# Batch 0 of a cross-attention and mixture-of-experts kernel projected from unsplit fp32 operands, with its weight splits moved out of the head into slots 1 to 7

## Chip, cores and metric

The kernel runs on one core of one Trainium2 chip. The metric is the device time of one execution in microseconds (us), lower is better. Five engines with a queue each work side by side and meet at semaphores: TensorE (PE, matmuls), VectorE (DVE), ScalarE (ACT), GpSimd (POOL) and SyncE (SP, which here only starts DMAs).

## The reference

Eight batches of 128 tokens, width 256. Each batch is normalised, attends to its own 128 context rows and to itself (256 keys, 16 query heads in 4 groups that share a key/value head, head width 128, RMS norm and rotary positions on queries and keys), is projected back and added; then a layer norm and an 8-expert feed-forward part with top-2 gating.

```python
def xattn(draft, context, Wq, Wk, Wv, Wo, ...):     # 8 batches, fp32
    q = rms_norm((draft @ Wq.T).reshape(b, 128, 16, 128), q_norm_w)
    kv_in = concatenate([context, draft], axis=1)   # 256 keys
    k = rms_norm((kv_in @ Wk.T).reshape(b, 256, 4, 128), k_norm_w)
    v = (kv_in @ Wv.T).reshape(b, 256, 4, 128)
    q, k = rope(q, draft_pos), rope(k, all_pos)
    probs = softmax(q @ k.T / sqrt(128))
    return (probs @ v).reshape(b, 128, 2048) @ Wo.T
x = x + xattn(layernorm(x), ctx, ...)
x = x + experts_top2(layernorm(x), router_w, down_w, up_w)
```

## The kernel before

The work is cut in 32 groups (8 batches by 4 key/value heads). A slot is the work of one group `g` = 4b + s: scores, softmax and transposes of the group itself, the projected queries of group g + 1, the attention values and output projection of group g - 1, and one of four key/value projections of the next batch (`kv_unit`). Slots 0 to 8 and the last ones are written out, the others are a loop of eight. On each engine the order is fixed by hand in the function `slot` of that engine, and semaphores tie the engines together.

Numbers are fp32 and are split for the matmul: `hi` is the value rounded to fp32r, `lo` is the rest, and one product is three fp32r matmuls (`three`: hi x lo, lo x hi, hi x hi). Everything that feeds a matmul is split by one ScalarE copy (hi, e.g. `split_w`, `q_high`, `p_high`, `att_high`) and one VectorE or GpSimd subtraction (lo, e.g. `q_low`, `p_low`, `att_low`, `w_lo_pool`). The ten weight tiles of 512 KB (`wK`, `wV`, four `wQ`, four `wO`) go through five buffers `w_raw` and are split once: four by the start of slot 0, the others in slots 0 to 3.

The head (all before slot 0) makes the sine and cosine tables, normalises batch 0, projects its keys, values and first queries, rotates and transposes them. `keep_busy` is a string of transposes of the identity matrix whose result nobody reads. A rotated product takes one VectorE multiplication by the tables (`k_products`, `q_products`) and an addition of halves (`rotate`), which in the slots is GpSimd's. Squares for the RMS norm come from ScalarE after the multiplication, since they overwrite the PSUM bank.

In a slot ScalarE does: four exponentials (each waits for the bias `sbias` that VectorE makes from the score maxima), copies for keys, attention and values, `q_squares`, `q_high`, `p_high` 0, `k_squares` in slots with s < 2, `p_high` 1. VectorE ends its slot with `q_low` (which lets TensorE start the next scores), `p_low` 0 and `p_low` 1, and only then takes the maxima of the next group.

Of the kernel before, what the change touches and what calls it, by code (L numbers as in the profile page):

```python
# [45 lines left out]
def xattn_ffn(nc, x_d, ctxT_d, pos_d, w_d, norm_d, ffn_in_d, up_d, freq_d, out_d):  # L46
# [22 lines left out]
    with ExitStack() as ctx:  # L69
# [38 lines left out]
        x2, xn2, x_out = (later_tokens[:, i, :] for i in range(3))  # L108
        bn6 = sb("bn6", [P, 2, 6])
# [6 lines left out]
        ctx_raw = sb("ctx_raw", [P, DT, P])  # L116
        cT_hi = sb("cT_hi", [P, DT, P], F32R)
# [33 lines left out]
        x2T = sb("x2T", [P, DT, P])  # L151
        lmax = sb("lmax", [P, 1])
# [45 lines left out]
        s_xTps, s_xThi, s_xTlo = sem("xT_in_psum"), sem("xT_hi_made"), sem("xT_lo_made")  # L198
        s_chi, s_clo = sem("ctx_hi_made"), sem("ctx_lo_made")
# [16 lines left out]
        s_att, s_ahi, s_alo = sem("att_in_psum"), sem("att_hi_made"), sem("att_lo_made")  # L216
        s_wo = sem("projected")
# [72 lines left out]
        def _(sp):  # L290
            def load_ctx(r):
                sp.dma_start(ctx_raw[:, :, :], ctx_rows[r, :].rearrange("p (t n) -> p t n", t=DT)).then_inc(s_ctx, 16)

            def load_w(c):
                sp.dma_start(raw(c), w_d[c]).then_inc(s_w[c], 16)
# [13 lines left out]
            sp.dma_start(x_ln[:, :], x_rows[P:2 * P, :]).then_inc(s_xln, 16)
            sp.wait_ge(s_chi, KV)  # L310
            sp.wait_ge(s_clo, KV)
            load_ctx(slice(P, 2 * P))

            split_by = ((s_wlo_dve, 1), (s_wlo_pool, 1), (s_wlo_dve, 2), (s_wlo_pool, 2), (s_wlo_dve, 4))
            for c, (split, count) in zip(w_order[RAW:], split_by):
                sp.wait_ge(split, count)
                load_w(c)

            def step(g, b):
# [12 lines left out]
                if b + 2 < B:  # L332
                    sp.wait_ge(s_chi, g + 2 * KV)
                    sp.wait_ge(s_clo, g + 2 * KV)
                    load_ctx(rows(2))
# [4 lines left out]
            for b in range(2):  # L340
                step(KV * b, b)
# [8 lines left out]
        def _(pool):  # L350
# [77 lines left out]
            def k_norm(u):  # L428
# [43 lines left out]
            def slot(g, n):  # L472
# [854 lines left out]
```

## Time and profile before

| | |
|---|---|
| time, median of 3 runs | 338.14 us (337.51 to 339.35) |
| profiled execution: time / span | 338.13 us / 336.4 us |
| PE, DVE, ACT, POOL busy | 92%, 85%, 72%, 69% of the span |
| start of the scores of groups 0, 1, 2, 3 | 30.72, 39.99, 52.60, 61.99 us |
| start of the scores of groups 4, 5, 6 | 70.99, 79.59, 87.98 us |
| mean granted TensorE clock | 0.984 of full |

The span is the time from the first to the last instruction; the execution is 1.7 us longer. Starts of scores mark the slots. From about 50 us to 280 us TensorE is busy all the time; before it, not.

### The profile page before, as it was taken

How to read it: one execution, taken by the hardware profiler on the slowest of the kernel's cores; microseconds unless marked ns; L12 is line 12 of the kernel's file. 1: busy time of each engine (PE TensorE's matmuls, PEld its weight loads, DVE VectorE, ACT ScalarE, POOL GpSimd, SP SyncE). 2: the span in 40 equal slices, each digit the busy share in tenths (PEclk: the TensorE clock that was granted, in tenths of full speed). 3: DMA queues.
4: the chain of work that ended last, by engine and by line, in shares of the span. 5: the costliest groups of instructions: out<-in, count | busy, mean ns of one | idle time of the engine just before them, and what ended most of it. 6: DMA issues, size and time to landing. Idle time of an engine off the chain costs nothing.

```text
span 336.4 us, 6673 instructions
## 1 busy us (share of the span) xinstructions
PE 311.1 (92%) x1960; PEld 271.0 (81%) x1960; DVE 287.4 (85%) x623; ACT 242.2 (72%) x876; POOL 232.3 (69%) x351
## 2 busy tenths in 40 slices
PE   7568679999999999999999999999999999989984
PEld 6447468888888898888888898889888888777872
DVE  4699969888988998899989998899889988978763
ACT  3559867877877878777776787788877777667631
POOL 5779999878886677847884788677785786335300
PEclk9699998999999999999999999999999999999999
DMA  4930130000100010001000010001000000001001
GB/s 138 352 112 30 50 109 0 2 1 16 33 3 0 17 50 0 3 11 52 2 0 3 17 47 0 0 16 47 0 0 0 32 2 0 2 1 34 0 0 33
DMA packets 6794, 10.19 MB, mean 30 GB/s; under 512 B 1008, under 2 KB 5488, under 8 KB 6768
## 3 DMA queue, kind: packets, MB, share of 16 engines
q1 hardware_dynamic: 6768, 9.88, 8.9%
q8 instruction: 12, 0.20, 0.2%
q14 instruction: 14, 0.11, 0.1%
HBM read 8.83 MB, written 1.05 MB: 29 GB/s over the span
## 4 chain that ended last, share of the span: by engine, by line
PE 76%; DVE 9%; POOL 7%; ACT 4%; issue 3%; DMA 1%; SPq 0%; DVEq 0%; POOLq 0%; ACTq 0%
PE ps_pT L1048 7%; PE ps_tr L1048 7%; PE ps_o L1043 5%; PE ps_s L1043 4%; PE ps_s L1045 4%; PE ps_s L1044 4%; PE ps_o L1045 4%; PE ps_o L1044 4%; PE ps_q L1043 4%; PE ps_q L1045 4%; PE ps_q L1044 4%; PE ps_pT L1045 4%; PE ps_pT L1044 4%; PE ps_pT L1043 4%; PE ps_kv L1045 3%; PE ps_kv L1044 3%
## 5 line engine op out<-in xcount | busy, mean ns | idle before, releaser
L630 ACT ACTIVATE probs<-ps_s,sbias,qscale 128x256 f32<-128x256 f32 x124 | 68.7, 562 | 39.7 <-DVE sbias L827 39.7
L698 DVE TENSOR_TENSOR pT_lo<-ps_pT,pT_hi 128x512 fp32r<-128x512 f32 x64 | 43.8, 685 | 8.1 <-ACT pT_hi L515 7.8
L252 POOL TENSOR_TENSOR qrot<-qprod 128x256 f32<-128x256 f32 x31 | 22.8, 737 | 38.3 <-DVE qprod L727 38.0
L515 ACT ACTIVATE pT_hi<-ps_pT 128x512 fp32r<-128x512 f32 x64 | 38.2, 598 | 9.9 <-PE ps_pT L1048 9.9
L1048 PE MATMUL ps_pT<-ident,probs 128*128 128x128 f32 x256 | 38.8, 274 | 4.8 <-DVE probs L854 3.3
L727 DVE TENSOR_TENSOR qprod<-ps_q,q_tab 128x1024 f32<-128x1024 f32 x32 | 39.0, 1220 | 2.4 <-PE ps_q L1045 1.5
L1043 PE MATMUL ps_s<-kT_lo,qT_hi 128*128 128x256 f32 x128 | 38.7, 302 | 1.7 <-DVE qT_lo L698 1.6
L820 DVE TENSOR_REDUCE ps_o<-ps_s 128x2 f32<-128x512 f32 x62 | 40.0, 688 | 0.0
L1043 PE MATMUL ps_o<-w_lo,aT_hi 128*128 128x256 f32 x128 | 39.7, 310 | 0.0
L1048 PEld LDWEIGHTS ps_pT<-ident,probs 128*128 128x128 f32 x256 | 30.4, 140 | 11.5 <-DVE probs L854 5.2
L442 POOL TENSOR_TENSOR probs<-probs,rsums_pool 128x512 f32<-128x512 f32 x31 | 32.9, 1060 | 6.4 <-DVE rsums_pool L1000 6.4
L1045 PE MATMUL ps_o<-w_hi,aT_hi 128*128 128x256 f32 x128 | 36.6, 286 | 0.0
L1044 PE MATMUL ps_o<-w_hi,aT_lo 128*128 128x256 f32 x128 | 36.5, 285 | 0.0
L1045 PE MATMUL ps_s<-kT_hi,qT_hi 128*128 128x256 f32 x128 | 36.1, 282 | 0.0
L1044 PE MATMUL ps_s<-kT_hi,qT_lo 128*128 128x256 f32 x128 | 36.0, 281 | 0.0
L406 POOL TENSOR_TENSOR qscale<-qve,neg_half 128x4 f32<-128x4 f32 x32 | 34.1, 1066 | 2.5
L532 ACT ACTIVATE ps_q<-ps_q 128x128 f32<-128x128 f32 x128 | 35.4, 280 | 0.0
L698 DVE TENSOR_TENSOR qT_lo<-ps_tr,qT_hi 128x512 fp32r<-128x512 f32 x31 | 21.4, 690 | 16.3 <-ACT qT_hi L515 15.6
L1043 PE MATMUL ps_q<-w_lo,xT_hi 128*128 128x512 f32 x64 | 26.2, 409 | 1.0 <-POOL w_lo L383 0.8
L1043 PEld LDWEIGHTS ps_o<-w_lo,aT_hi 128*128 128x128 f32 x128 | 24.7, 193 | 2.3 <-DVE aT_lo L698 1.1
L1043 PEld LDWEIGHTS ps_s<-kT_lo,qT_hi 128*128 128x128 f32 x128 | 24.3, 190 | 2.1 <-issue 1.8
L1045 PE MATMUL ps_q<-w_hi,xT_hi 128*128 128x512 f32 x64 | 25.3, 396 | 0.0
(190 smaller groups left out, 998.7 us busy)
## 6 DMA issues: line engine op xcount, KB each, us to landing
w_raw<-in_weights SPq DMA_DIRECT2D x10, 512.0 KB, 4.7
x_ln<-in_x SPq DMA_DIRECT2D x8, 128.0 KB, 2.1
ctx_raw<-in_ctxT SPq DMA_DIRECT2D x8, 128.0 KB, 2.1
x_res<-in_x SPq DMA_DIRECT2D x8, 128.0 KB, 2.1
out<-later_tokens SPq DMA_DIRECT2D x8, 128.0 KB, 1.9
ffn_in_w<-in_experts_in SPq DMA_DIRECT2D x1, 136.0 KB, 6.8
norm_w<-in_norms SPq DMA_DIRECT2D x1, 128.0 KB, 6.5
up_w<-in_experts_out SPq DMA_DIRECT2D x1, 128.0 KB, 7.8
```

Of the source, the lines that this page charges most:

```text
L406: g_.tensor_tensor(dst, var, neg_half[:, 0:cols], ALU.pow).then_inc(done, step)
L442: g_.tensor_tensor(probs[:, 2:4, :], probs[:, 2:4, :], rsums_pool[:, :].unsqueeze(2).to_broadcast([P, 2, KEYS]), ALU.mult).then_inc(s_pn_p ...
L515: return a_.activation(dst, src, ACT.Copy)
L532: ins = a_.activation(head, head, ACT.Square, accum_out=ss[:, h:h + 1])
L630: ins = a_.activation(probs[:, h, :], ps_s[h // 2][:, (h % 2) * KEYS:(h % 2 + 1) * KEYS], ACT.Exp, bias=sbias[:, h:h + 1], scale=qscale[:, ...
L698: return v_.tensor_tensor(dst, src, hi.bitcast(F32), ALU.subtract)
L727: return v_.tensor_tensor(out[:, :, :, :], src, by, ALU.mult)
L820: v_.tensor_reduce(smax[:, 2 * t:2 * t + 2], ps_s[t][:, :].rearrange("p (h n) -> p h n", h=2), AX.X, ALU.max, negate=True).then_inc(s_max[ ...
L1043: t_.matmul(out, l_hi, r_lo, start=first, stop=False)
L1044: t_.matmul(out, l_lo, r_hi, start=False, stop=False)
L1045: return t_.matmul(out, l_hi, r_hi, start=False, stop=last)
L1048: return t_.matmul(out, src, ident[:, :], is_transpose=True, start=True, stop=True)
```

## The change

1. **Batch 0 from unsplit operands.** `project_whole` multiplies the raw fp32 weights with raw fp32 activations, one matmul where `three` had three: keys, values and the four query groups of batch 0, and its four output projections (`output_whole`). The copies and subtractions that split batch 0's x, context and attention go.
2. **Splits later.** The head splits on ScalarE only `wK`, `wV`, `wQ` (their `lo`: `wK` on VectorE in slot 0, the two others on GpSimd at the end of the head). The seven others move into slots: on ScalarE one between `q_squares` and `q_high` in slots 1 to 5 (`w_act`), and one at the end of slots 2 and 3 (`w_late`); on VectorE one right after `q_low` in slots 1 to 4 (`w_dve`); on GpSimd at the end of slots 3 (two) and 7.
3. **Tables.** Only batch 0's angles (128 columns in place of 256) are made ahead of the first products; the 896 others are made on VectorE alone, where GpSimd had taken three steps. Two constants of the range reduction in place of three. GpSimd waits at the head's end for the later tables.
4. **Order in the head.** All products (k, k, q) come ahead of the later angles, VectorE rotates into three different buffers, and value splits go into slot 0.
5. **Loads.** Positions and frequencies come as one tile, `wK` in two halves, context 0 and the norm weights from ScalarE's queue, the norm weights already repeated for all partitions.
6. 24 flips of `keep_busy` at either end of the head, in place of 28 and 16.

```diff
-        w_late = {0: (wQ + 3, wO + 1), 1: (wO + 2,), 2: (wO + 3,)}
-        w_dve = {0: (wQ + 2, 5), 1: (wQ + 3, 7)}
-        w_pool = {0: (wO + 1, 8), 1: (wO + 2, 9), 3: (wO + 3, 10)}
-        first_trig, later_trig = slice(0, 4 * HALF), slice(4 * HALF, 2 * B * HALF)
+        w_act = {1: wQ + 1, 2: wQ + 2, 3: wQ + 3, 4: wO + 2, 5: wO + 3}
+        w_late = {2: wO, 3: wO + 1}
+        w_dve = {1: (wQ + 1, 4), 2: (wQ + 2, 5), 3: (wQ + 3, 7), 4: (wO + 2, 9)}
+        w_pool = {3: (wO + 1, 8), 7: (wO + 3, 10)}
+        first_trig, later_trig = slice(0, 2 * HALF), slice(2 * HALF, 2 * B * HALF)
...
@@ SyncE, head
-            sp.dma_start(pos_i[:, :], pos_d).then_inc(s_pos, 16)
-            sp.dma_start(freq[:, :], freq_d.partition_broadcast(P)).then_inc(s_pos, 16)
+            sp.dma_start(pos_freq[:, :], pos_d).then_inc(s_pos, 16)
+            sp.dma_start(raw(wK)[:, 0:GRP], w_d[wK][:, 0:GRP]).then_inc(s_wk_half, 16)
             sp.dma_start(x_ln[:, :], x_rows[0:P, :]).then_inc(s_xln, 16)
...
@@ GpSimd, end of the head
             q_scale(0)
+            w_lo_pool(wV, 2)
+            pool.wait_ge(s_ctx_next, 16)
+            ctx_lo(KV, ctx_next)
+            w_lo_pool(wQ, 3)
             ln1(KV)
-            w_lo_pool(wQ + 1, 4)
-            pool.wait_ge(s_kvps, 3)
-            ctx_lo(32, 2 * KV)
+            pool.wait_ge(s_trig, 4)
             k_tables(KV, 1)
...
@@ ScalarE, slot
                 if n + 1 < GROUPS:
                     q_squares(g + 1)
+                    if n in w_act:
+                        split_w(w_act[n])
                     q_high(g + 1)
...
@@ VectorE, slot
                 if n + 1 < GROUPS:
                     q_low(g + 1)
+                if n in w_dve:
+                    split_w(*w_dve[n])
...
@@ TensorE
+            def project_whole(ps, lT, c, tiles=range(DT)):
+                for t in tiles:
+                    ins = t_.matmul(ps[:, :], lT[:, t, :], raw(c)[:, t * GRP:(t + 1) * GRP],
+                                    start=t == 0, stop=t == DT - 1)
+                return ins
...
-            keep_busy(28, ps_tr)
+            keep_busy(24, ps_tr)
+            pe.wait_ge(s_ctx, 16)
+            pe.wait_ge(s_wk_half, 16)
+            project_whole(ps_kv, ctx_raw, wK, range(1))
             x_flip(0)
...
-                    queries(g + 1, p if s < 3 else 1 - p, (s + 1) % KV)
+                    if n + 1 < KV:
+                        queries_whole(n + 1)
+                    else:
+                        queries(g + 1, p if s < 3 else 1 - p, (s + 1) % KV)
```

ScalarE's order in slot 2, before. `ps_s` are scores, `ps_tr` transposed queries or keys, `ps_pT` the transposed probabilities and the attention, `w_hi<-w_raw` is one weight split.

```order
L630 ACTIVATE probs,psums<-ps_s,sbias,qscale 128x256 x4
L515 ACTIVATE kT_hi<-ps_tr 128x4x128
L515 ACTIVATE aT_hi<-ps_pT 128x512
L515 ACTIVATE v_hi<-ps_kv 128x512
L532 ACTIVATE ps_q,qss<-ps_q 128x128 x4
L515 ACTIVATE qT_hi<-ps_tr 128x512
L515 ACTIVATE pT_hi<-ps_pT 128x2x256 x2
L515 ACTIVATE w_hi<-w_raw 128x1024
```

The same slot on ScalarE in the changed kernel.

```order
L651 ACTIVATE probs,psums<-ps_s,sbias,qscale 128x256 x4
L533 ACTIVATE kT_hi<-ps_tr 128x4x128
L533 ACTIVATE later_tokens<-ps_pT 128x512
L533 ACTIVATE v_hi<-ps_kv 128x512
L549 ACTIVATE ps_q,qss<-ps_q 128x128 x4
L533 ACTIVATE w_hi<-w_raw 128x1024
L533 ACTIVATE qT_hi<-ps_tr 128x512
L533 ACTIVATE pT_hi<-ps_pT 128x2x256 x2
L533 ACTIVATE w_hi<-w_raw 128x1024
```

A weight split now stands between the squares and the copy of the next group's queries; the one at the slot's end was there before. The attention is copied whole (`later_tokens`).

VectorE's order at the end of slot 2 and the start of slot 3, before.

```order
L698 TENSOR_TENSOR kT_lo<-ps_tr,kT_hi 128x4x128
L698 TENSOR_TENSOR aT_lo<-ps_pT,aT_hi 128x512
L698 TENSOR_TENSOR v_lo<-ps_kv,v_hi 128x512
L698 TENSOR_TENSOR qT_lo<-ps_tr,qT_hi 128x512
L698 TENSOR_TENSOR pT_lo<-ps_pT,pT_hi 128x2x256 x2
L820 TENSOR_REDUCE ps_o<-ps_s 128x2 x2
```

The same place in the changed kernel.

```order
L722 TENSOR_TENSOR kT_lo<-ps_tr,kT_hi 128x4x128
L722 TENSOR_TENSOR v_lo<-ps_kv,v_hi 128x512
L722 TENSOR_TENSOR qT_lo<-ps_tr,qT_hi 128x512
L722 TENSOR_TENSOR w_lo<-w_raw,w_hi 128x1024
L722 TENSOR_TENSOR pT_lo<-ps_pT,pT_hi 128x2x256 x2
L847 TENSOR_REDUCE ps_o<-ps_s 128x2 x2
```

The attention's subtraction has gone and a weight's has come between the queries and the probabilities, ahead of the next maxima.

TensorE's head in the changed kernel, from its second row to the first scores; `w_raw` with `ctx_raw` or `x2T` is an unsplit projection (`x2T` holds batch 0's transposed x).

```order
L1077 MATMUL ps_tr<-ident 128x128 x4
L1082 REGISTER_ALU
L1082 COMPARE_AND_BRANCH
L1097 MATMUL ps_kv<-w_raw,ctx_raw 128x512
L1077 MATMUL ps_tr<-ident,xn 128x128 x2
L1097 MATMUL ps_kv<-w_raw,ctx_raw 128x512
L1097 MATMUL ps_s<-w_raw,x2T 128x512 x2
L1097 MATMUL ps_q<-w_raw,x2T 128x512 x2
L1097 MATMUL ps_pT<-w_raw,ctx_raw 128x512 x2
L1077 MATMUL ps_tr<-ident,krot_n 128x128 x4
L1097 MATMUL ps_pT<-w_raw,x2T 128x512 x2
L1077 MATMUL ps_s<-ident,later_tokens 128x128 x4
```

Where each of these five projections was six matmuls behind a wait for a split weight, each is now two with no split ahead of it.

## Rows read from the trace of the kernel before

**Rows 1.** Busy time in a stretch; columns: engines, granted clock, DMA share, GB/s.

```profile
80.00:120.00 40.00, 40.00 (x257) 35.18 (x256) 36.11 (x81) 30.10 (x114) 29.84 (x47) 1.00 0.04 11
```

**Rows 2.** Chain of waits that ended last, to 52 us: start, length, what.

```profile
1.25 2.95 DMA freq<-in_frequencies
...
16.81 1.89 POOL w_lo L383
...
25.47 1.73 DVE probs L754
...
44.95 2.35 POOL w_lo L383
```

**Rows 3.** TensorE in order of time: start, length, operation, in brackets idle time before.

```profile
2.26 6.00 PE L1048 MATMUL ps_tr<-ident 128*128 128x128 f32 x28 [2.26 <-POOL tie_edge L368]
...
13.56 0.63 PE L1044 MATMUL ps_kv<-w_hi,cT_lo 128*128 128x512 f32 x1
13.99 0.63 PE L1045 MATMUL ps_kv<-w_hi,cT_hi 128*128 128x512 f32 x1
...
27.20 1.91 PE L1048 MATMUL ps_s<-ident 128*128 128x128 f32 x16
```

**Rows 4.** Granted clock at two places, stretches as in rows 1.

```profile
17.00:18.00 1.00, 1.00 (x4) 0.64 (x2) 0.96 (x2) 0.57 (x5) 1.00 (x1) 0.50 0.00 0
19.00:20.00 1.00, 0.82 (x4) 0.68 (x5) 0.91 (x3) 0.59 (x1) 0.86 (x3) 1.00 0.00 0
...
50.00:51.00 1.00, 1.00 (x7) 1.00 (x6) 0.50 (x1) 1.00 (x3) 1.00 (x2) 0.50 0.00 0
```

**Rows 5.** TensorE: a query projection and what follows; an unsplit fp32 product of 256 columns.

```profile
81.09 0.39 PE L1043 MATMUL ps_q<-w_lo,xT_hi 128*128 128x512 f32 x1
...
82.49 0.40 PE L1043 MATMUL ps_pT<-pT_lo,v_hi 128*128 128x512 f32 x1
...
114.95 0.59 PE L1135 MATMUL ps_q<-up_w,agT 128*128 128x256 f32 x2
115.38 0.60 PE L1048 MATMUL ps_pT<-ident,probs 128*128 128x128 f32 x4
```

**Rows 6.** VectorE in order of time, head and slot 0.

```profile
16.17 1.23 DVE L727 TENSOR_TENSOR kprod<-ps_kv,k_tab 128x1024 f32<-128x1024 f32 x1 [1.77 <-POOL k_tab L393]
17.43 1.98 DVE L252 TENSOR_TENSOR krot<-kprod 128x256 f32<-128x256 f32 x1
19.34 0.41 DVE L253 TENSOR_TENSOR krot<-kprod 128x256 f32<-128x256 f32 x1
...
37.94 1.21 DVE L698 TENSOR_TENSOR w_lo<-w_raw,w_hi 128x1024 fp32r<-128x1024 f32 x1
```

**Rows 7.** ScalarE: first exponentials of slots 0 to 3 and 5, one split.

```profile
33.23 0.56 ACT L630 ACTIVATE probs<-ps_s,sbias,qscale 128x256 f32<-128x256 f32 x1 [0.35 <-DVE sbias L827]
...
43.72 0.57 ACT L630 ACTIVATE probs<-ps_s,sbias,qscale 128x256 f32<-128x256 f32 x1 [1.10 <-DVE sbias L827]
...
55.50 0.56 ACT L630 ACTIVATE probs<-ps_s,sbias,qscale 128x256 f32<-128x256 f32 x1 [1.07 <-DVE sbias L827]
...
62.45 1.05 ACT L515 ACTIVATE w_hi<-w_raw 128x1024 fp32r<-128x1024 f32 x1
64.58 0.56 ACT L630 ACTIVATE probs<-ps_s,sbias,qscale 128x256 f32<-128x256 f32 x1 [1.07 <-DVE sbias L827]
...
82.50 0.56 ACT L630 ACTIVATE probs<-ps_s,sbias,qscale 128x256 f32<-128x256 f32 x1 [1.75 <-DVE sbias L827]
```

**Rows 8.** ScalarE and VectorE, slot 5's `q_high` to slot 6's first exponential.

```profile
86.40 0.60 ACT L515 ACTIVATE qT_hi<-ps_tr 128x512 fp32r<-128x512 f32 x1
...
89.73 1.28 DVE L820 TENSOR_REDUCE ps_o<-ps_s 128x2 f32<-128x512 f32 x2
...
91.11 0.56 ACT L630 ACTIVATE probs<-ps_s,sbias,qscale 128x256 f32<-128x256 f32 x1 [0.78 <-DVE sbias L827]
```

**Rows 9.** The group of all `p_low`: busy, mean ns of one, idle before it.

```profile
L698 DVE TENSOR_TENSOR pT_lo<-ps_pT,pT_hi 128x512 fp32r<-128x512 f32 x64 | 43.8, 685 | 8.1 <-ACT pT_hi L515 7.8
```

More of the change, by code:

```diff
@@ L309, in _ @@
[L309 to L317, printed above, removed]
+            sp.wait_ge(s_kvps, KV)
+            sp.wait_ge(s_wlo_pool, 1)
@@ L319, in step, with more_weights @@
+            load_w(sp, wO)
+            sp.wait_ge(s_qps, 1)
+            sp.wait_ge(s_wlo_pool, 2)
+            load_w(sp, wQ + 3)
+            sp.wait_ge(s_wlo_dve, 1)
+            load_w(sp, wO + 1)
+            def more_weights():
+                sp.wait_ge(s_qps, 2)
+                sp.wait_ge(s_wlo_dve, 2)
+                load_w(sp, wO + 2)
+                sp.wait_ge(s_qps, 3)
+                sp.wait_ge(s_wlo_dve, 3)
+                load_w(sp, wO + 3)
             def step(g, b):
@@ L332, in step @@
                 if b + 2 < B:
[L333 to L335 removed]
+                    sp.wait_ge(s_chi, g + KV)
+                    sp.wait_ge(s_clo, g + KV)
+                    load_ctx(sp, rows(2))
                 if b >= 2:
@@ L338, in step @@
                     sp.dma_start(out_rows[rows(-2), :], x_out[:, :]).then_inc(s_store, 16)
-            for b in range(2):
-                step(KV * b, b)
+            step(0, 0)
+            more_weights()
+            step(KV, 1)
             with sp.Fori(0, B - 4) as turn:
@@ L771, in _ @@
             ln1_moments(0)
-            dve.wait_ge(s_chi, KV)
-            low(cT_lo[:, :, :], ctx_raw[:, :, :], cT_hi[:, :, :]).then_inc(s_clo, KV)
+            link(angles(v_, later_trig))
             ln1_apply(0)
-            split_w(wK, 1)
-            x_low(0, 0)
-            dve.wait_ge(s_turns, 1)
-            subtract_turns(later_trig, TWO_PI[0])
-            dve.wait_ge(s_ktab, KV)
+            turn_counts(later_trig)
+            whole_turns(later_trig)
+            dve.wait_ge(s_ktab, KV // 2)
             k_products(0, 0, 0)
@@ L783, in _ @@
             dve.wait_ge(s_kadd, 2)
+            dve.wait_ge(s_ktab, KV)
             k_products(0, 0, 1, ps_s[0])
+            dve.wait_ge(s_kprod, 4)
+            rotate(v_, qrot, kcos, ksin).then_inc(s_kadd, 2)
+            dve.wait_ge(s_qtab, KV)
+            q_products(0, 0)
+            dve.wait_ge(s_qprod, 1)
+            rotate(v_, first_rows, qcos, qsin).then_inc(s_qrot, 1)
+            for part in TWO_PI:
+                subtract_turns(later_trig, part)
+            clamp(later_trig)
+            k_low(2, 0, 0)
+            q_low(0, ps_s[1])
+            k_low(4, 0, 1, ps_o)
             ln1(KV)
-            split_w(wV, 3)
             dve.wait_ge(s_bn, 2 * KV)
             ln1_moments(KV)
-            dve.wait_ge(s_qtab, KV)
-            q_products(0, 0)
-            dve.wait_ge(s_kprod, 4)
-            dve.wait_ge(s_kn, 2)
-            rotate(v_, krot, kcos, ksin).then_inc(s_kadd, 2)
-            dve.wait_ge(s_qprod, 1)
-            rotate(v_, qrot, qcos, qsin).then_inc(s_qrot, 1)
-            subtract_turns(later_trig, TWO_PI[1])
-            subtract_turns(later_trig, TWO_PI[2])
-            clamp(later_trig)
-            k_low(2, 0, 0)
-            k_low(4, 0, 1, ps_o)
-            q_low(0, ps_pT[1])
-            v_low(0, 0, 0)
-            v_low(0, 0, 1, ps_pT[0])
             def slot(g, n):
@@ L859, in slot @@
                     v_.bn_stats(bn6[:, 1, :], x2[:, :]).then_inc(s_bn2, KV)
-                if early_att(n):
+                if early_att(n) and not whole_att(n):
                     att_low(g)
@@ L869, in slot @@
                     k_low(g - s + KV + 2 * (s - 1), 1 - p, s - 2)
-                if 1 <= n <= GROUPS and not early_att(n):
+                if 1 <= n <= GROUPS and not early_att(n) and not whole_att(n):
                     att_low(g)
@@ L1143, in output, with output_whole @@
                     ins.then_inc(s_wo, 1)
+            def output_whole(s):
+                pe.wait_ge(s_w[wO + s], 16)
+                for h in range(REP):
+                    ins = t_.matmul(ps_o[:, 0:D], first_rows[:, h, :], raw(wO + s)[:, h * D:(h + 1) * D],
+                                    start=s == 0 and h == 0, stop=s == KV - 1 and h == REP - 1)
+                ins.then_inc(s_wo, 1)
             def values_pair(g, p, s, j):
@@ L1231, in slot @@
                 if nxt:
-                    if s == 0:
+                    if n == 0:
+                        pe.wait_ge(s_wlo_dve, 1)
+                    if n == 2:
+                        pe.wait_ge(s_wlo_pool, 1)
+                    if s == 0 and n > 0:
                         pe.wait_ge(s_vlo, g + KV)
```

239 lines of the change are left out of this document (128 added, 111 removed).

## The prediction

> **What bounds the kernel now.** I read first the busy time by stretches, then the starts of the scores, then the chain of waits and the order in time of the first 90 us. Between 80 and 120 us TensorE is busy for 40.00 of 40.00 us [rows 1]: the slots are its own, and a gain there would need less work on it. The starts of the scores tell where it is not so. Slots 0, 1 and 2 take 9.27, 12.61 and 9.39 us, later ones of the same four kinds 8.4 to 9.7, and ahead of slot 0 lie 30.72 us in which little but preparation happens. The chain of waits to 52 us passes through the frequencies' load, through VectorE's angles, and twice through a weight split on GpSimd (1.89 and 2.35 us) [rows 2]. From slot 6 on the two kernels do nearly the same (a GpSimd split in slot 7, which has room there), so what counts is when that stretch begins. I take the first exponential of a slot on ScalarE, E(n), as the mark: E(0) = 33.23, E(1) = 43.72, E(2) = 55.50, E(3) = 64.58, E(5) = 82.50 [rows 7], E(6) = 91.11 us [rows 8].
>
> A second ring in a slot is nearly as long as TensorE's: exponentials, `q_squares`, `q_high`, `p_high`, `p_low`, maxima, bias, next exponentials. In slot 5 it closes in 91.11 - 82.50 = 8.61 us [rows 7, 8] while TensorE's own slot there is 87.98 - 79.59 = 8.39. ScalarE's 72% over the span hides that: the ring has next to no slack.
>
> **Part 1, the head up to the first key products.** VectorE starts its first products at 16.17 us, after an idle 1.77 for GpSimd's tables [rows 6]. Ahead lies the frequencies' broadcast, 2.95 us, landing at 4.20 [rows 2]. A plain load of positions and frequencies should land at 2.6 to 3.0. The angles took from 4.4 to 9.5 us for 256 columns with GpSimd working at the same SBUF tiles; half the columns, one subtraction less and no GpSimd beside it is some 1.8 us, so the angles end near 4.8. From the statistics of batch 0 to its normalised rows took 2.3 us; x is now behind 256 KB of weights and I take it at 5, so the rows are there at 7.3. TensorE's 24 flips at 6.00 / 28 = 0.214 us end at 2.26 + 5.1 = 7.4 [rows 3]. Then the keys' projection and two flips.
>
> What an unsplit product costs is in the trace: 256 columns block TensorE for 115.38 - 114.95 = 0.43 us [rows 5], so a 512-column tile 0.86, and a unit of two 1.72. A split unit of six takes 82.49 - 81.09 = 1.40 [rows 5], so unsplit costs 0.32 us more of TensorE each time, and an output projection (four of 0.43 against twelve of 0.127) about 0.2. The other bound is the clock: at 1.2 GHz a 512-column fp32r matmul takes 0.43 us, 13.99 - 13.56 [rows 3], twice its time at 2.4, and a unit then 3.4.
>
> The Trainium skill ("FP8 and Floating Point Precision", TensorE Precision Notes) has true fp32 as four passes through the array; against three fp32r products that speaks against the change for a busy TensorE. The trace agrees with 0.43 us for 256 columns at 2.4 GHz.
>
> With the clock at 2.4 from about 8.5 us the keys are there at 9.9, at 1.2 GHz at 11.2. I take 10.5 for the first products: 5.7 us earlier than 16.17.
>
> **Part 2, from the products to E(0).** VectorE is the queue that sets the end. It has three products of 1.15 us, three pairs of rotations of 0.7, two subtractions on 896 columns at 1.1, a clamp of 0.65 and three `lo` of 0.6: 3.45 + 2.1 + 2.2 + 0.65 + 1.8 = 10.2 us. One stall is to be added: a rotation took 1.98 us with a GpSimd weight split beside it, its second half 0.41 [rows 6], and the subtraction in the chain 1.73 [rows 2]. I add 1.3. Scores(0) then start at 10.5 + 10.2 + 1.3 = 22.0, and the closing 24 flips (1.91 / 16 = 0.12 each [rows 3], so 2.9 us from about 18 to 19.5) end at about the same time. Before it was 30.72 - 16.17 = 14.55 us for this stretch, now 11.5. E(0) follows 2.5 us later, as 33.23 [rows 7] follows 30.72: 24.5.
>
> **Part 3, slot 0.** VectorE now has there the split of `wK` (1.21 us [rows 6]) and two value `lo`, 2.4 us ahead of `q_products`, so these end at E(0) + 3.3. GpSimd's `rotate` (1.45) follows, if its queue is free: it still has `wV`, the context, `wQ`, a norm and four tables, about 8.1 us from its last scale near 20, so until 28; the products end at 27.8. Then flips 0.45, `q_high` 0.55, `p_high`, `k_squares`, `p_high` (2.1), `p_low` 0.65, maxima and bias 1.38: 10.3 us for the slot, against 43.72 - 33.23 = 10.5 [rows 7]. E(1) = 34.8, and the lead is 8.9 us.
>
> **Part 4, slots 1 to 5, where part is given back.** ScalarE's split of 1.05 us [rows 7] stands between `q_squares` and `q_high`, in the ring. VectorE's of 1.21 stands between `q_low` and both `p_low`, in the ring as well. Behind ScalarE's split wait `q_high`, `q_low`, hence TensorE's next scores, and behind VectorE's both `p_low` and the maxima. For s < 2, from the start of `q_high` to the maxima took 89.73 - 86.40 = 3.33 us [rows 8], set by ScalarE's two `p_high` with `k_squares` between; with the split VectorE sets it: 0.55 + 0.65 + 1.21 + 2 x 0.6 (0.685 long with overlap [rows 9]) = 3.6. So:
> - slots 1 and 4: 8.61 + 1.05 + 0.25 = 9.9 each. Slot 1's present 11.78 (55.50 - 43.72) holds GpSimd's 2.35 us split, which goes.
> - slot 2: 64.58 - 55.50 = 9.08 [rows 7], less 0.25 of waiting for TensorE, plus 1.05, plus 0.95 (no `k_squares` covers VectorE's split here) = 10.8.
> - slot 3: 9.3 - 0.3 + 1.05 + 0.9 = 10.95.
> - slot 5: 8.61 + 1.05 = 9.65.
>
> The sum is 51.2 us against 91.11 - 43.72 = 47.4 now [rows 7, 8]: 3.8 us are given back. The removed `att_low` and attention split free VectorE only where it waits. The late splits at the ends of slots 2 and 3 end inside the wait for the bias, 4.4 us after `q_high`. TensorE's extra 0.3 and 0.2 per slot lie inside too: its slots 1 to 5 sum to about 44.8 (8.9, 9.5, 9.2, 8.8, 8.4), 6 less than the ring. If that cover is gone they cost 1.7 in all. GpSimd's two splits in slot 3 end about 1 us after E(4), before the products of slot 4. Loads of the moved weights start a slot or more ahead of their splits.
>
> The Trainium skill ("GPSIMD Engine Reference", Key points) has GpSimd sharing its SBUF interfaces with VectorE, in contention with VectorE instructions that have two SBUF inputs. A weight split is such an instruction. By the long rotation it agrees; by that rule the four splits beside GpSimd's additions could take up to 0.4 us more each, 1.6 together, inside the range.
>
> **The sum.** 338.13 (the profiled execution, equal to the median of 338.14) - 8.9 + 3.8 = 333.0 us.
>
> **Rivals.**
> 1. *The forecast*: head gains, ring gives back. 333.0, own range 330.5 to 335.5 (the head's two clock bounds and the stall, each about 1.3 us).
> 2. *The splits hide.* For it: ScalarE is at 72%, and TensorE has its extra 1.7 us. Against: ring and TensorE are 0.2 us apart in slot 5. Slots 1 to 5 at 44.8: gain 8.9 + 2.6 = 11.5, 326.6.
> 3. *The clock stays low in the head.* Before, it rose only between 17 and 19 us [rows 4], after 6 us of work that had begun at 11.8, and the first 28 flips ran slowly throughout [rows 3]. If it rises again only at 18: keys 11.2, x keys 14.6, queries 18, values 19.7 and 21.9, flips to 25.7; E(1) = 38.6, a lead of 5.1. 338.1 - 5.1 + 3.8 = 336.8. Against: TensorE now works from 2.26 on with hardly a pause. The skill ("TensorE: Matmul & The Clock Gate", What's actually happening) has activity release the throttle; here the row at 19 us shows it released after work.
> 4. *Slower: the clock falls in the slots.* The ring leaves TensorE waiting 1 to 2 us in each of slots 1 to 4. Before, a wait of 2 us in slot 1 was followed by 1.2 GHz at 50 us [rows 4], for some 3 us. A fall like that costs up to 1.7, mostly inside the slack. If one slot of 9.2 us of matmuls runs wholly at 1.2 GHz, it lasts 18.4 in place of 10.8, +7.6: 340.6. It decides from a lead of 5.1 lost, that is two thirds of such a slot. Against: in slot 0 TensorE waited as much, in shorter pieces, and kept the clock.
> 5. *The lead is lost on GpSimd's queue.* It waits for the later tables at the head's end; `q_rotate` of slot 0 stands behind. Each us that the clamp or the sines come late is one of E(1). From 4 us on there is no change: 337.5.
>
> **Numbers.** Chances: forecast 0.50, splits hide 0.22, low clock in the head 0.16, slower by the clock 0.07, no lead 0.05. A measurement of this kernel can tell about 0.5%, 1.7 us, from no change: faster is under 336.4. Rival 3 lies on that line and is halved. Faster 0.80, within 0.13, slower 0.07. The range 327.0 to 336.8 leaves out the slower ones and a part of rival 2.
>
> **What would show it.** Step 1: first `kprod` at 9.9 to 11.3. Step 2: scores(0) at 21 to 23.5, E(0) at 24 to 26. Step 3: E(1) at 34 to 36 and no idle for a weight split. Step 4: the five distances E(n+1) - E(n) at 9.9, 10.8, 11.0, 9.9, 9.7, with TensorE idle ahead of scores and its releaser `qT_lo`. Part 4 is wrong if they are 8.9 to 9.5 with TensorE full. The forecast is wrong if granted clock 0.50 shows after 10 us.

## The result and the profile after

The changed kernel takes 335.94 us (median of 20 runs, 335.58 to 337.35) against 337.68 us for the kernel before (20 runs, 336.82 to 339.35): ratio 0.9948, 95% interval 0.9933 to 0.9962. It is 1.7 us faster, where 5.1 were forecast from the profiled execution. The profiled execution of the changed kernel took 337.07 us, span 335.3, so it stands 1.06 us below that of before (338.13); it is one of the slower of the 20, and why is part of what follows.

Busy time of TensorE and its clock in 40 slices of 8.4 us, from the page of the changed kernel's profile. TensorE has no slice under 9 from slice 10 on until the last ones, and a lower clock shows in slice 4 (25 to 34 us), where before it showed in slices 2 and 7.

```profile
PE   7995999979999999999999999999999999889984
...
PEclk9997899999999999999999999999999999999999
```

VectorE in the head and in slot 0 of the changed kernel (start, length, operation; in brackets idle time before it). The first products answer to 16.17 in [rows 6], the split of `wK` to 37.94 there.

```profile
8.00 0.43 DVE L739 TENSOR_SCALAR xn<-x_ln,mv,rstd 128x256 f32<-128x256 f32 x1 [0.89 <-POOL rstd L427]
...
10.12 1.22 DVE L751 TENSOR_TENSOR kprod<-ps_kv,k_tab 128x1024 f32<-128x1024 f32 x1
...
16.10 2.93 DVE L778 SCALAR_TENSOR_TENSOR probs<-cos_t,probs 128x896 f32<-128x896 f32 x2
...
24.06 2.93 DVE L722 TENSOR_TENSOR w_lo<-w_raw,w_hi 128x1024 fp32r<-128x1024 f32 x1
26.91 1.28 DVE L722 TENSOR_TENSOR v_lo<-ps_pT,v_hi 128x512 fp32r<-128x512 f32 x2
28.11 1.21 DVE L751 TENSOR_TENSOR qprod<-ps_q,q_tab 128x1024 f32<-128x1024 f32 x1
```

GpSimd over the same time: two weight splits, the norm's first step (`ve`), the last of its tables and the first half of the additions (`qrot`) that slot 0 waits for. Then its two splits in slot 3; VectorE's there starts at 64.78 us and stands in the lines below them.

```profile
20.52 2.39 POOL L404 TENSOR_TENSOR w_lo<-w_raw,w_hi 128x1024 fp32r<-128x1024 f32 x1
...
23.56 2.35 POOL L404 TENSOR_TENSOR w_lo<-w_raw,w_hi 128x1024 fp32r<-128x1024 f32 x1
25.87 1.17 POOL L425 TENSOR_TENSOR ve<-mv,ln_eps 128x1 f32<-128x1 f32 x1
...
28.95 0.46 POOL L414 TENSOR_TENSOR k_tab<-norm_sw,sin_t 128x128 f32<-128x128 f32 x1
29.40 0.73 POOL L259 TENSOR_TENSOR qrot<-qprod 128x256 f32<-128x256 f32 x1
...
64.06 2.39 POOL L404 TENSOR_TENSOR w_lo<-w_raw,w_hi 128x1024 fp32r<-128x1024 f32 x1
...
68.09 2.36 POOL L404 TENSOR_TENSOR w_lo<-w_raw,w_hi 128x1024 fp32r<-128x1024 f32 x1
```

```profile
64.78 2.75 DVE L722 TENSOR_TENSOR w_lo<-w_raw,w_hi 128x1024 fp32r<-128x1024 f32 x1
...
68.65 0.68 DVE L722 TENSOR_TENSOR pT_lo<-ps_pT,pT_hi 128x512 fp32r<-128x512 f32 x1
```

The VectorE split that began at 24.06 ends at 26.99, 1.1 us after GpSimd's, and the one of 64.78 ends 1.1 us after GpSimd's of 64.06: both last as if their own 1.2 us had only begun when GpSimd was done. This overlap in time of two splits, a VectorE one that starts while a GpSimd one is under way, is called a collision below.

ScalarE's first exponentials of slots 1 to 5, as in [rows 7].

```profile
37.09 0.56 ACT L651 ACTIVATE probs<-ps_s,sbias,qscale 128x256 f32<-128x256 f32 x1 [1.88 <-DVE sbias L854]
...
47.46 0.57 ACT L651 ACTIVATE probs<-ps_s,sbias,qscale 128x256 f32<-128x256 f32 x1 [2.25 <-DVE sbias L854]
...
58.32 0.56 ACT L651 ACTIVATE probs<-ps_s,sbias,qscale 128x256 f32<-128x256 f32 x1 [2.61 <-DVE sbias L854]
...
70.62 0.56 ACT L651 ACTIVATE probs<-ps_s,sbias,qscale 128x256 f32<-128x256 f32 x1 [3.77 <-DVE sbias L854]
...
80.36 0.57 ACT L651 ACTIVATE probs<-ps_s,sbias,qscale 128x256 f32<-128x256 f32 x1 [2.04 <-DVE sbias L854]
```

Busy time and granted clock of the changed kernel in slot 0 (columns as in [rows 1]): the clock falls after TensorE has waited 2.1 us for the `wK` split and begins to wait again.

```profile
28.00:29.00 1.00, 0.74 (x4) 0.23 (x2) 1.00 (x2) 0.00 (x0) 1.00 (x4) 0.78 0.79 303
29.00:30.00 1.00, 0.00 (x0) 0.00 (x0) 0.97 (x3) 0.65 (x5) 1.00 (x2) 0.50 0.84 303
...
35.00:36.00 1.00, 1.00 (x9) 1.00 (x9) 1.00 (x2) 0.21 (x1) 0.95 (x1) 0.81 0.00 0
```

The marks of the forecast, from the profiles (E(n) is the first exponential of slot n on ScalarE):

| | before | forecast | after |
|---|---|---|---|
| first key products | 16.17 | 10.5 | 10.12 |
| scores of group 0 | 30.72 | 22.0 | 21.54 |
| E(0) | 33.23 | 24.5 | 24.15 |
| slot 0, E(1) - E(0) | 10.5 | 10.3 | 12.94 |
| slot 1 | 11.78 | 9.9 | 10.37 |
| slot 2 | 9.08 | 10.8 | 10.86 |
| slot 3 | 9.30 | 10.95 | 12.30 |
| slot 4 | 8.62 | 9.9 | 9.74 |
| slot 5 | 8.61 | 9.65 | 9.46 |
| lead at E(1) / at E(6) | | 8.9 / 5.1 | 6.6 / 1.3 |

### The profile page after: what moved, and what is told of

Its sections match the earlier page's. It is cut to its first block, busy times and chain, and to the rows that moved or that the text cites. A ratio compares the mean times of both kernels' runs of the same rounds, so it can differ in the third digit from the quotient of the medians.

```text
span 335.3 us, 6634 instructions
## 1 busy us (share of the span) xinstructions
PE 314.3 (94%) x1932; PEld 266.7 (80%) x1932; DVE 284.4 (85%) x618; ACT 240.9 (72%) x875; POOL 230.0 (69%) x348
## 3 DMA queue, kind: packets, MB, share of 16 engines
HBM read 8.83 MB, written 1.05 MB: 29 GB/s over the span
## 4 chain that ended last, share of the span: by engine, by line
PE 67%; DVE 12%; ACT 12%; issue 5%; POOL 0%; DVEq 0%; ACTq 0%
PE ps_tr L1077 7%; PE ps_pT L1077 7%; PE ps_o L1072 4%; PE ps_s L1072 4%; ACT probs L651 4%; PE ps_s L1074 4%; PE ps_s L1073 4%; PE ps_o L1074 4%; PE ps_o L1073 4%; PE ps_pT L1074 3%; PE ps_q L1074 3%; PE ps_q L1072 3%; PE ps_q L1073 3%; PE ps_pT L1073 3%; PE ps_pT L1072 3%
## 5 line engine op out<-in xcount | busy, mean ns | idle before, releaser
L1077 PE MATMUL ps_pT<-ident,probs 128*128 128x128 f32 x256 | 39.7, 278 | 5.7 <-DVE probs L885 4.6
L427 POOL TENSOR_TENSOR qscale<-qve,neg_half 128x4 f32<-128x4 f32 x32 | 33.0, 1032 | 2.5
L1072 PE MATMUL ps_o<-w_lo,aT_hi 128*128 128x256 f32 x112 | 34.2, 305 | 0.0
L1074 PE MATMUL ps_o<-w_hi,aT_hi 128*128 128x256 f32 x112 | 31.5, 281 | 0.0
L1073 PE MATMUL ps_o<-w_hi,aT_lo 128*128 128x256 f32 x112 | 31.5, 281 | 0.0
L1072 PE MATMUL ps_pT<-pT_lo,v_hi 128*128 128x512 f32 x62 | 25.3, 408 | 1.3 <-DVE pT_lo L722 1.3
L549 ACT ACTIVATION_READ_ACCUMULATOR ps_q<-ps_q 128x1 f32 x128 | 25.4, 199 | 0.0
L651 ACT ACTIVATION_READ_ACCUMULATOR probs<-ps_s,sbias,qscale 128x1 f32 x124 | 24.7, 199 | 0.0
```

The lines of the kernel that those rows point to most:

```text
L427: g_.tensor_tensor(dst, var, neg_half[:, 0:cols], ALU.pow).then_inc(done, step)
L549: ins = a_.activation(head, head, ACT.Square, accum_out=ss[:, h:h + 1])
L651: ins = a_.activation(probs[:, h, :], ps_s[h // 2][:, (h % 2) * KEYS:(h % 2 + 1) * KEYS], ACT.Exp, bias=sbias[:, h:h + 1], scale=qscale[:, ...
L1072: t_.matmul(out, l_hi, r_lo, start=first, stop=False)
L1073: t_.matmul(out, l_lo, r_hi, start=False, stop=False)
L1074: return t_.matmul(out, l_hi, r_hi, start=False, stop=last)
```

## The experiments

Ten kernels, all variants of the changed kernel. Times are medians; "ratio" is against the kernel before on the same chip, with its 95% interval; the changed kernel's own is 0.9948 [0.9933, 0.9962].

**wq_late.** One GpSimd split moved out of the way of VectorE's in slot 0.

```diff
             ctx_lo(KV, ctx_next)
-            w_lo_pool(wQ, 3)
             ln1(KV)
...
+                if n == 0:
+                    w_lo_pool(wQ, 3)
```

> The changed kernel with one move: GpSimd's split of the first query weights goes from the head's end to the end of slot 0, so that it no longer runs beside VectorE's split of the key weights, which took 2.93 us there. Theory 1 (a VectorE split lasts as long as a GpSimd split that runs beside it, and slot 0 pays for it): that VectorE split falls to 1.2 to 1.7 us, the first exponential of slot 1 comes 1.7 to 2.7 us earlier than 37.09 (the low clock from 28.6 to 35.3 us may go with it), time 333.5 to 334.5 against 335.9 of the changed kernel. Theory 2 (GpSimd's queue is what is late in slot 0, the long split only fills a wait): the split shortens, but the additions of slot 0 do not come earlier than they do now by more than 0.5 us, time 335.4 to 336.

335.2 us, ratio 0.9899 [0.9873, 0.9926]. VectorE's split, in the profile of wq_late:

```profile
24.14 1.21 DVE L723 TENSOR_TENSOR w_lo<-w_raw,w_hi 128x1024 fp32r<-128x1024 f32 x1
```

It fell from 2.93 to 1.21, slot 0 from 12.94 to 10.42 us, and the clock stayed at 1.00 from 26 to 40 us. E(1) stands at 34.64, where the forecast had 34.8. The additions of slot 0 begin at 27.77 in place of 29.40 us, and here GpSimd waits for VectorE's products:

```profile
27.77 0.73 POOL L259 TENSOR_TENSOR qrot<-qprod 128x256 f32<-128x256 f32 x1 [0.82 <-DVE qprod L752]
```

So the GpSimd split at its old place was what made slot 0 long, and VectorE's split is long only beside it. This run does not part theory 1 from theory 2, though: the edit also takes 2.35 us out of GpSimd's queue. In the changed kernel GpSimd went straight from its last table (done at 29.41) into the additions, and VectorE's products ended at 29.32, so the two queues were ready within 0.1 us of each other, and both became shorter here. An estimate from the rows: GpSimd's `ve`, 1.17 us while VectorE's long split was still under way, takes 0.21 in wq_late. Without the collision, but with GpSimd's split left where it was, its queue would have been free at about 28.4, so some 1.0 of the 1.6 us is the collision's own and the rest needs the shorter queue as well. No run shows the two apart.

The median is above the 333.5 to 334.5 expected; by the ratio it is 334.3. The gain in time, 0.7 us by the medians and 1.7 by the ratios, is below the 2.4 us of E(1): slot 1 stayed at 10.29 us, with the moved GpSimd split (35.39 to 37.80) now in it, and slot 2 rose from 10.86 to 11.33.

**wo_late.** The same for slot 3.

```diff
-        w_pool = {3: (wO + 1, 8), 7: (wO + 3, 10)}
+        w_pool = {4: (wO, 6), 5: (wO + 1, 8), 7: (wO + 3, 10)}
...
-                if n == KV - 1:
-                    w_lo_pool(wO, 6)
```

> The changed kernel with GpSimd's splits of the first two output weights moved from the end of slot 3 to the ends of slots 4 and 5. Theory 1: VectorE's split in slot 3, 2.75 us now, falls to 1.2 to 1.5, and slot 3 (first exponential to first exponential, 12.30 us) to 10.9 to 11.1; time 1.3 us less than the changed kernel, 334.6. Theory 2 (slot 3 is long because of its two ScalarE splits and the key and value copies): slot 3 stays over 12 us and the time is the same within 0.3 us.

336.02 us, ratio 0.9928 [0.9899, 0.9956]. VectorE's split in slot 3 fell from 2.75 to 1.22 and the slot from 12.30 to 10.77, as theory 1 had it: 1.53 us off both. Here GpSimd's queue is no rival, since in the changed kernel it stood idle for 1.47 us ahead of its next additions (71.93). The time did not fall by 1.3 us: slot 5 rose from 9.46 to 9.87 and slot 6 from 9.45 to 10.35, with GpSimd's second output split now from 87.98 to 90.38, ahead of that slot's rotation of the queries, and the interval takes in the changed kernel's ratio. In slot 0, which is the same code, this profile has no low clock and 12.13 us, against 12.94: that is the clock's part of slot 0, 0.8 us. Slot 1 is 9.72 here, 0.65 less than after. What wq_late took off slot 0 apart from the clock is then 12.13 - 10.42 = 1.71, as much as its VectorE split lost, 2.93 - 1.21 = 1.72.

**both_late.** Both edits.

> Both collisions of splits removed from the changed kernel (wq_late and wo_late together, nothing else). If the two are separate and what they cost is carried to the end: slot 0 at 10.4 us and slot 3 at 10.8, a gain of 1.7 + 1.5 us less the 0.9 that slot 6 lost in wo_late to a GpSimd split at its start: 333 to 334.5. If slack swallows the second: the time of wq_late.

334.77 us, ratio 0.9884 [0.987, 0.9899]; slots 0 and 3 at 10.41 and 10.77, slot 6 at 10.37. Within their slots the two are separate. In time the kernel is 1.2 us below the changed one by the medians, just short of the range expected, and 2.2 by the ratios, of the 3.2 that the two cost together. What wo_late adds to wq_late cannot be seen at the end: the intervals overlap, and the first exponential of slot 7 stands at 97.26 us here and at 97.21 in wq_late. Slot 3 wins 1.5, and slots 5 (9.88) and 6 pay 0.4 and 0.9 for the moved GpSimd splits. That is the rival's result, though by the price of the move and not by slack.

**off_act.** ScalarE's splits out of the ring.

```diff
-        w_act = {1: wQ + 1, 2: wQ + 2, 3: wQ + 3, 4: wO + 2, 5: wO + 3}
-        w_late = {2: wO, 3: wO + 1}
-        w_dve = {1: (wQ + 1, 4), 2: (wQ + 2, 5), 3: (wQ + 3, 7), 4: (wO + 2, 9)}
-        w_pool = {3: (wO + 1, 8), 7: (wO + 3, 10)}
+        w_late = {0: wQ + 1, 1: wQ + 2, 2: wO, 3: wQ + 3, 4: wO + 1, 5: wO + 2, 6: wO + 3}
+        w_dve = {1: (wQ + 1, 4), 2: (wQ + 2, 5), 4: (wQ + 3, 7), 6: (wO + 2, 9)}
+        w_pool = {5: (wO + 1, 8), 7: (wO + 3, 10)}
...
                     q_squares(g + 1)
-                    if n in w_act:
-                        split_w(w_act[n])
                     q_high(g + 1)
```

> The changed kernel with ScalarE's splits taken out of the ring: each stands at the end of a slot, one in each of slots 0 to 6, in place of between the squares and the copy of the queries. VectorE's splits still come right after the subtraction of the queries, in slots 1, 2, 4 and 6, and GpSimd's in 3, 5 and 7. Theory (ring): slots 1 to 5 lose 1.05 us each where the ring binds, so their sum falls from 52.7 us to 47 to 48.5; time 330.5 to 332.5. Rival (TensorE or the order of arrival at slot 6 binds anyway): the sum of slots 1 to 5 falls by less than 2 us, time 334 to 336.

332.14 us, ratio 0.9803 [0.9775, 0.9831]. Slots 1 to 5 are 8.90, 10.19, 9.11, 8.84, 8.64, together 45.7 us against 52.7: seven less, where 4 to 6 were expected. The edit also takes the VectorE split out of slot 3 and its collision with it (1.5 us), which the expectation had left out, and this profile has no low clock in slot 0, worth 0.65 in slot 1: that leaves 4.9 us. The clean reading is in slots 1, 2, 4 and 5, where VectorE's splits are as many as before. Against slot0_flips, which has the changed kernel's order and no low clock (9.72, 10.85, 9.74 and 9.44 us), they are 0.65 to 0.9 us shorter each, most of a ScalarE split of 1.05, and TensorE is now busy for all but 0.04 us of each, so that its own work is the bound there. Slot 6 gives back 1.75: 11.20 against 9.45 us, and GpSimd's queue shows why, in off_act:

```profile
83.68 2.39 POOL L403 TENSOR_TENSOR w_lo<-w_raw,w_hi 128x1024 fp32r<-128x1024 f32 x1
86.03 0.72 POOL L258 TENSOR_TENSOR qrot<-qprod 128x256 f32<-128x256 f32 x1
```

The rotation of the next queries starts the moment that split ends.

**off_ring.** As off_act, with VectorE's split ahead of `q_low` in place of behind it.

```diff
+                if n in w_dve:
+                    split_w(*w_dve[n])
                 if n + 1 < GROUPS:
                     q_low(g + 1)
-                if n in w_dve:
-                    split_w(*w_dve[n])
```

> As off_act, and VectorE's splits now stand ahead of the subtraction of the queries, where VectorE waits for ScalarE (2.3 us idle in slot 3). Theory (ring): no split is left in the ring, slots 1 to 5 go down to TensorE's own 44.8 to 46 us, a further 1 to 2 us below off_act, time 329.5 to 331.5. Rival: VectorE's splits cost nothing after the queries either, same time as off_act within 0.4 us; or a split ahead of the queries delays them where it does not fit, and the time is above off_act's.

332.01 us, ratio 0.9795 [0.9766, 0.9825], the same as off_act within 0.4 us: the rival. Slots 1 to 5 sum to 46.3 us, not under off_act's 45.7. Slot 2 is 0.3 shorter (9.87), slots 3 and 5 about 0.4 longer (9.49, 9.00). VectorE's splits cost little on either side of `q_low` once ScalarE's are gone; what VectorE had given back in part 4 of the forecast was not the dear part.

**act_after_q.** Two lines swapped: `q_high` first, then the split.

```diff
                     q_squares(g + 1)
+                    q_high(g + 1)
                     if n in w_act:
                         split_w(w_act[n])
-                    q_high(g + 1)
```

> The changed kernel with two lines swapped: in slots 1 to 5 ScalarE copies the queries first and splits the weight right after. Theory (the ring closes through the second p_high as well as through the queries): in slots 1, 4 and 5 the split still lies ahead of both p_high and k_squares, so these slots stay within 0.4 us of 10.4, 9.7 and 9.5; slots 2 and 3, whose ends VectorE sets, get about 0.5 to 1.0 shorter unless VectorE's split, which now waits longer for its high part, takes it back. Time within 1 us below the changed kernel. Rival (only the queries' path counts): each of the five slots gets about 1 us shorter and the time falls to 331 to 332.

335.63 us, ratio 0.9923 [0.9902, 0.9944], the same as the changed kernel by the intervals. Slots 1 to 5: 9.67, 10.84, 12.31, 9.44, 9.55. None of the five is a microsecond shorter for it (slot 1's 0.7 is the clock's: it is 9.7 as well in wo_late, no_flips and slot0_flips, which have no low clock and the old order in slots 0 and 1). In slots 2 and 3 VectorE's split took the place, as the expectation had as a possibility: it waits 0.25 us for ScalarE's part, begins only about 0.6 us earlier in the slot, lasts 2.00 and 3.32 us in place of 1.39 and 2.75, and so ends at the same place of the slot, 8.3 and 9.2 us after its first exponential. The rival, that only the queries' path counts, is out: in slots 1, 4 and 5 the ring closes through both `p_high` as well.

**no_flips.** The first 24 flips left out.

```diff
-            keep_busy(24, ps_tr)
             pe.wait_ge(s_ctx, 16)
```

> The changed kernel without the 24 flips that keep TensorE busy before the first projection. Nothing else is left out. If TensorE's clock in the head is what the flips buy (my third rival in its pure form): the first projections run at 1.2 GHz, a 512-column unsplit product takes 1.7 in place of 0.86 us, and the first exponential comes 1.5 to 5 us later than 24.15; time 1.5 to 5 us above the changed kernel, 337.5 to 341. If they buy nothing: the same time within 0.5 us.

337.73 us, ratio 0.9978 [0.996, 0.9995]: 1.0 us above the changed kernel by the ratios, 1.8 by the medians, at or below the lower end of what was expected in time, and inside it at E(0), 26.55 against 24.15. In the profile of no_flips (TensorE, start and length):

```profile
8.88 1.91 PE L1097 MATMUL ps_kv<-w_raw,ctx_raw 128*128 128x512 f32 x2
10.59 2.58 PE L1097 MATMUL ps_s<-w_raw,x2T 128*128 128x512 f32 x3
...
13.44 1.88 PE L1097 MATMUL ps_q<-w_raw,x2T 128*128 128x512 f32 x4
```

The half projection at 8.88 blocks TensorE for 1.71 us (next start 10.59); from 13.44 on a whole one takes that long (the next starts at 15.15). After, with the flips:

```profile
7.41 1.36 PE L1097 MATMUL ps_kv<-w_raw,ctx_raw 128*128 128x512 f32 x2
8.60 0.38 PE L1077 MATMUL ps_tr<-ident,xn 128*128 128x128 f32 x2
8.82 1.02 PE L1097 MATMUL ps_kv<-w_raw,ctx_raw 128*128 128x512 f32 x2
9.68 1.88 PE L1097 MATMUL ps_s<-w_raw,x2T 128*128 128x512 f32 x4
11.40 1.88 PE L1097 MATMUL ps_q<-w_raw,x2T 128*128 128x512 f32 x4
```

The half at 7.41 takes 1.19, the one at 8.82 takes 0.86: TensorE went from 1.2 to 2.4 GHz at about 8 us. The third rival did not happen; this is a milder form of it, as the rate doubles between 10.59 and 13.44 and not at 18 us. Of the 2.4 us at E(0) slot 0 gives back 0.6 (11.54 us, against 12.13 in wo_late). VectorE's split there starts later in GpSimd's (25.39 to 27.73), lasts 2.25 us and ends once more 1.1 us after it:

```profile
26.56 2.25 DVE L722 TENSOR_TENSOR w_lo<-w_raw,w_hi 128x1024 fp32r<-128x1024 f32 x1
```

**slot0_flips.** 24 flips in slot 0, in TensorE's two waits there.

```diff
                     if n == 0:
+                        keep_busy(12, ps_tr)
                         pe.wait_ge(s_wlo_dve, 1)
...
                 if n == 0:
+                    keep_busy(12, ps_tr)
                     pe.wait_ge(s_vlo, KV)
```

> The changed kernel with 12 flips of the identity on TensorE in slot 0 ahead of its wait for the split key weights, and 12 behind that projection, where it waits 2.1 and 1.5 us. Of the 20 timed runs of the changed kernel 7 had a mean granted clock of 0.990 or 0.991 and took 336.8 to 337.4 us, 13 had 0.995 to 1.0 and took 335.6 to 336.0. Theory (the low clock after 28.6 us in the profile is what these 7 runs paid for, and TensorE's waits in slot 0 bring it on): every run has a clock of 0.995 or more and none is above 336.3; median 335.6 to 336.0. Rival (the spread is not the clock's, or the flips come in the way): the spread stays, or the median rises by 0.3 us or more.

335.52 us, 335.31 to 336.16 in six runs with clocks of 0.998 or 0.999, ratio 0.9928 [0.9899, 0.9956]; slots 0 and 1 at 12.15 and 9.72 us. It went as theory said, but six runs with no low one are no proof where 7 of 20 were low: at that rate six in a row come up about one time in thirteen. That the low clock costs 0.8 us in slot 0 and 0.65 in slot 1 is read from profiles of the same code with and without it.

**best.** All of it in one.

```diff
+        w_late = {0: wQ + 1, 1: wQ + 2, 2: wO, 3: wO + 1, 4: wQ + 3, 5: wO + 2, 6: wO + 3}
+        w_dve = {1: (wQ + 1, 4), 2: (wQ + 2, 5), 5: (wQ + 3, 8), 6: (wO + 2, 9)}
+        w_pool = {3: (wO + 1, 7), 7: (wO + 3, 10)}
...
-            w_lo_pool(wQ, 3)
...
+                if n == 0:
+                    w_lo_pool(wQ, 3)
...
-                    if n in w_act:
-                        split_w(w_act[n])
...
+                if n in w_dve:
+                    split_w(*w_dve[n])
                 if n + 1 < GROUPS:
                     q_low(g + 1)
-                if n in w_dve:
-                    split_w(*w_dve[n])
```

> All that was learned in one kernel: ScalarE's splits at the ends of slots 0 to 6, VectorE's ahead of the queries' subtraction in slots 1, 2, 5 and 6, GpSimd's first query split at the end of slot 0, its two output splits in slot 3, where VectorE now has none. Slot 0 at 10.4 in place of 12.1 to 12.9, slots 1 to 5 at 46, slot 6 at 9.5 to 9.8 in place of 10.7 to 11.2. Against off_ring that is 1.7 + 1.2 us less: 329.5 to 330.5. Rival (GpSimd's queue is then the bound in slots 0, 1 and 3, since it carries more there): within 0.5 us of off_ring.

330.55 us (330.28 to 330.85), ratio 0.9761 [0.9748, 0.9774]: 8.1 us below the kernel before by the ratio, and 5.4 (medians) to 6.3 (ratios) below the changed one. Slots 0 to 6 are 10.40, 10.11, 9.51, 9.49, 9.46, 9.32, 9.94. Slot 0 came out as expected; slots 1 to 5 sum to 47.9 where 46 were expected, slot 6 is a little over its 9.8, and so the kernel is 1.5 us under off_ring (medians) and not 2.9. Slot 1, which now holds GpSimd's moved split, has the largest part of that; the rest is not explained by any run. The head, untouched, now keeps its lead: E(6) at 82.79 against 91.11 before.

**best_flips.** best with the flips of slot0_flips.

> The same two strings of 12 flips in the kernel best, whose waits of TensorE in slot 0 are shorter. Expected: 330.3 to 330.8, the same as best within 0.4 us, since best had no low clock in slot 0. If the flips delay the probabilities' transposes there, 0.5 to 1 us more.

330.80 us (330.04 to 331.6), ratio 0.9783 [0.9754, 0.9812]: the same as best.

## Why the prediction was wrong

The direction held and the time lies in the range, but the gain was forecast at 5.1 us and came to 1.7. Point by point, against the profiled execution:

- **Part 1 and 2, the head: right in its marks.** The rows of x are ready later than forecast (VectorE makes them at 8.00, not 7.3), and the clock rises at about 8 us, between the two bounds of the forecast. Products at 10.12 (10.5), scores at 21.54 (22.0), E(0) at 24.15 (24.5). A unit of unsplit matmuls blocks TensorE for 11.40 - 9.68 = 1.72 us, as worked out from a 256-column row. The two subtractions on 896 columns took 2.93 us where the term had 2.2; the 0.7 came out of the 1.3 us that were added for a stall.
- **Part 3, slot 0: the step that failed.** It priced the `wK` split at 1.21 us, from a row with no GpSimd split beside it, though the same part has GpSimd at `wV`, the context and `wQ` until 28 us. The two run at the same time and VectorE's takes 2.93, 1.72 us more; its products end at 29.32 in place of 27.8. GpSimd's own work, put at 8.1 us until 28, lasted 8.9 until 29.41, of which about 1.0 is `ve` beside VectorE's long split (the estimate under wq_late). With the GpSimd split moved away both are gone, and 1.71 us of the slot with them. (The terms as listed add up to 10.1 and not 10.3, which makes the miss 0.2 larger.) The low clock that follows in the profiled execution adds 0.8 there and 0.65 in slot 1. Slot 0 came to 12.94 in place of 10.3.
- **Part 4, the ring: right in mechanism, one term too small.** Slots 2, 4 and 5 came within 0.2 us of the forecast, and off_act wins back 0.65 to 0.9 us of ScalarE's 1.05 in each of four slots. Slot 3 is 1.35 us over: the same collision once more, 2.75 for 1.21, removed by wo_late. The forecast had GpSimd's two splits of slot 3 end about 1 us after E(4), away from VectorE's; they ran from 64.06 to 66.45 and from 68.09 to 70.45, ending 0.2 us before E(4), and the first of them met VectorE's.
- **The sum.** Lead at E(6): 5.1 forecast; -2.64 + 0.35 for slot 0 and E(0), -1.5 for slots 1 to 5 (slot 3's 1.35, slot 1's 0.47, the others -0.3), makes 1.3, and 1.06 is left at the end. Between the medians of 20 runs it is 1.7: most runs of the changed kernel have no low clock, which brings its median to 1.1 us below the profiled execution, and the median of the kernel before is 0.45 us below the execution from which the forecast counted.
- **What was cited of the Trainium skill.** The sentence on GpSimd and VectorE sharing SBUF interfaces was weighed with up to 0.4 us for a split, 1.6 in all. The page ("GPSIMD Engine Reference" of the Trainium skill, Key points) names just this kind of instruction, and [rows 6] had the size as well: a rotation of 1.98 us from 17.43 on where 0.41 was its own. The GpSimd split beside it, in the kernel before:

```profile
16.78 2.35 POOL L383 TENSOR_TENSOR w_lo<-w_raw,w_hi 128x1024 fp32r<-128x1024 f32 x1
```

It ended at 19.13 and the rotation at 19.41. The price of the collision was to be had from these two rows: VectorE waits out what is left of the GpSimd instruction.

- **Rivals.** The second (splits hide) did not happen: TensorE was busy for 48.3 of the 52.7 us of slots 1 to 5, and off_act shows what hiding them is worth. The third did not. The fourth happened in small, in slot 0, in the profiled execution and by their mean clocks in 6 of the 19 others; the forecast's own sign of being wrong, a granted clock of 0.50 after 10 us, showed from 29 to 35 us. It cost 1.45 us, where up to 1.7 was the price, mostly inside the slack. The fifth happened in part: the head's tables were not late, but GpSimd's queue was, as late in slot 0 as VectorE's, and it is what is late in slot 6 of off_act and wo_late.

What stays open: how much of the head's 9 us is due to the unsplit matmuls and how much to the loads and tables, which no kernel here takes apart; how the 1.7 us of slot 0 divide between VectorE's long split and GpSimd's queue; and why the clock falls in some runs only.

## What to carry to other kernels

Before work is moved between engines, lay the moved instruction's new time beside what the other engine does then: a VectorE subtraction with two SBUF inputs that starts during a 2.4 us GpSimd subtraction lasted here until that one was done and 1.1 us more. Moving the other engine's instruction away has its own price where it lands, 0.4 and 0.9 us for two of them here, so follow it there too. Work moved out of a head into steady slots is not free because an engine is at 72%: find the ring of dependent steps in a slot and put it where an engine in that ring waits, as the end of ScalarE's slot here. A lead won in the head is worth what the next slots leave of it, so follow it slot by slot, with one mark per slot.

## What the runs showed of the hardware

A 128x1024 fp32 subtraction from SBUF on VectorE takes 1.21 us alone, and 2.93 in slot 0 of the changed kernel, wo_late, off_act and off_ring, 2.25 in slot 0 of no_flips, and 2.75 in slot 3 of the changed kernel (3.32 in act_after_q), where a GpSimd subtraction of the same shape (2.35 to 2.40 us, itself not longer for it) was under way when it started. In each of these it ended 1.1 us after GpSimd's. It goes the other way as well: GpSimd's `ve`, 0.21 us in wq_late, took 1.17 when it began at 25.87 during VectorE's long split, and ended with it. VectorE subtractions that read PSUM kept their 0.68 us, as `pT_lo` at 68.65 beside GpSimd's split of 68.09. The Trainium skill's sentence on the shared interfaces ("GPSIMD Engine Reference", Key points) agrees with both, and 2.93 against 1.21 is its price here.

TensorE was granted 1.2 GHz in slot 0 in some executions and not in others of the same code up to there (the profiles of the changed kernel and of wo_late). Of 20 runs of the changed kernel 7 have a mean clock of 0.990 or 0.991 and 336.8 to 337.4 us, 13 have 0.995 to 1.0 and 335.6 to 336.0. So the 1.3 us between the two clumps go with the clock. That it is the clock's doing is likely and not proven: one run of wo_late had 0.991 and took only 335.4 us.
